# Key and value rows by residue class modulo 4: one 512-column matmul for both parts of two classes

## The diff under test

The four rows that a query needs are four consecutive rows, so there is exactly one of each residue class modulo 4. The table is laid out anew as `classes`: on its 80 partitions lie, for two classes at a time, the 20 high rows and the 20 low rows of each class, with the other class's 256 columns zero. A matrix `window` has a one in the four rows (two classes, high and low) that a query takes; one matmul of 512 columns then fetches two classes with both parts already added, and two such matmuls replace eight of 256 columns. `classes` is cleared by GpSimd and filled by eight DMAs per batch from `kvtab`. `window` comes from a row number per query, class and part (`segment_floors`, rounded in float16), which GpSimd spreads over 20 columns, TensorE transposes and VectorE compares, once for each half of the classes: six comparisons of 1024 columns in steps 2, 3, 4, 6, 7 and 8, and two of 512 columns at the start for the last four tiles of batch 0. The first two pairs still gather in the old way. The mask numbers (`neg`) are made by GpSimd and not by VectorE.

```diff
+        SPREAD_AT = {2: (1, 0), 3: (1, 1), 4: (2, 0), 6: (2, 1), 7: (3, 0), 8: (3, 1)}
...
-        onehot = a_r.put("onehot", [UE, KW, NT * P], BF16)
-        kvtab = a_r.put("kvtab", [U, NB, 2, 2 * D], F16)
+        window = a_r.put("window", [U, 2, NT * P], BF16)
+        seg_w = a_r.put("seg_w", [P, NT, 2, 2 * 2], F16)
+        floors8 = a_r.put("floors8", [P, 2 * 2 * 2], F32)
+        floors = a_r.put("floors", [P, 2 * 2 * 2], F32)
+        classes = a_r.put("classes", [U, NB, 2, 2, 2 * D], F16)
...
-            for b in range(1, NB):
-                sp.wait_ge(s_oh, b + 2)
-                at = slice(b * LQ, (b + 1) * LQ)
-                for off in range(1, KW):
-                    sp.dma_start(onehot[0:U, off, at], onehot[off:U + off, 0, at]).then_inc(s_shifted[b], 16)
+            sp.wait_ge(s_cleared, 1)
+            for b in range(NB):
+                sp.wait_ge(s_kvlo, b + 1)
+                for r in range(KW):
+                    for part in range(2):
+                        row = (r % 2 * 2 + part) * NJ
+                        sp.dma_start(classes[row:row + NJ, b, r // 2, :, r % 2 * D:(r % 2 + 1) * D],
+                                     kvtab[r:U:KW, b, part, :].rearrange("j (w d) -> j w d", w=2)).then_inc(s_table[b], 16)
...
+            pool.iota(floors8[:].rearrange("p (s r w) -> p s r w", s=2, r=2), pattern=[[-4, 2], [16 * NJ - 2, 2], [8 * NJ, 2]], base=8 * 1040 - 3,
+                      channel_multiplier=0, allow_small_or_imprecise_dtypes=True).then_inc(s_floor8, 1)
             pool.iota(jo[:], pattern=[[1, KW]], base=0, channel_multiplier=1,
                       allow_small_or_imprecise_dtypes=True).then_inc(s_jo, 1)
+            pool.wait_ge(s_floor8, 1)
+            pool.tensor_scalar(floors[:], floors8[:], 0.125, None, ALU.mult).then_inc(s_floor, 1)
+            pool.iota(jw[:], pattern=[[1, 1]], base=1040, channel_multiplier=1,
+                      allow_small_or_imprecise_dtypes=True).then_inc(s_jo, 1)
 
             pool.memset(peak_win[:], AMAX_FLOOR).then_inc(s_const, 1)
             pool.memset(peak_wout[:], AMAX_FLOOR).then_inc(s_const, 1)
+            pool.memset(classes[:].rearrange("p b s w n -> p (b s w n)").bitcast(F32), 0.0).then_inc(s_cleared, 1)
+            pool.wait_ge(s_segc, 1)
+            for off in range(KW):
+                ins = pool.tensor_scalar(neg[:, :, off], seg_c[:], float(off), NEG, ALU.is_lt, ALU.mult)
+            ins.then_inc(s_neg, 1)
...
+            def spread_floors(b):
+
+                at = slice(4, TB) if b == 0 else slice(b * TB, (b + 1) * TB)
+                n = (at.stop - at.start) * 8
+                pool.tensor_copy(seg_x[:, at.start - 4:at.stop - 4].rearrange("p n s (w j) -> p (n s w) j", w=4),
+                                 seg_w[:, at].rearrange("p n s w -> p (n s w)").unsqueeze(2).broadcast_to([P, n, NJ])
+                                 ).then_inc(s_segx, 1)
+
+            pool.wait_ge(s_segw, 1)
+            spread_floors(0)
             pool.wait_ge(s_const, 5)
             inv_std1(0, slice(0, 2))
+            spread_floors(1)
             inv_std1(1, slice(2, 4))
             inv_std1(2, slice(4, 6))
             inv_std1(3, slice(6, TB))
+            spread_floors(2)
+            spread_floors(3)
...
-            def segments_out(b):
-
-                if b == 0:
-                    pe.wait_ge(s_segc, 1)
+            def segments_out():
+
+                pe.wait_ge(s_segc, 1)
+                for n in range(4):
+                    mm = pe.transpose(bank0h[0:U, n * P:(n + 1) * P], seg_c[:, n:n + 1].broadcast_to([P, U]), ident16[:])
+                mm.then_inc(s_segp, 1)
+
+            def floors_out(dst, s, n):
+
+                return pe.transpose(dst, seg_x[:, n - 4, s, :], ident16[:])
+
+            def tail_floors_out():
+
+                pe.wait_ge(s_segx, 1)
+                for s in range(2):
+                    for t in range(4):
+                        mm = floors_out(tail_ps[:, (4 * s + t) * P:(4 * s + t + 1) * P], s, 4 + t)
+                mm.then_inc(s_segp, 1)
+
+            def batch_floors_out(b, s):
+
+                pe.wait_ge(s_segx, b + 1)
                 for t in range(TB):
-                    n = b * TB + t
-                    mm = pe.transpose(seg_ps[b][:, t * P:(t + 1) * P], seg_c[:, n:n + 1].broadcast_to([P, UE]), ident16[:])
+                    mm = floors_out(bank4h[0:U, t * P:(t + 1) * P], s, b * TB + t)
...
-                for off in range(KW):
-                    for part in range(2):
-                        mm = pe.matmul(dst[:, off * D:(off + 1) * D],
-                                       onehot[0:U, off, bass.ds(tile * P, P)], kvtab[:, b, part, col:col + D],
-                                       start=(part == 0), stop=(part == 1))
+                if u < 2:
+                    for off in range(KW):
+                        for part in range(2):
+                            mm = pe.matmul(dst[:, off * D:(off + 1) * D],
+                                           onehot[:, off, tile * P:(tile + 1) * P], kvtab[:, b, part, col:col + D],
+                                           start=(part == 0), stop=(part == 1))
+                else:
+                    for s in range(2):
+                        mm = pe.matmul(dst[:, s * 2 * D:(s + 1) * 2 * D], window[:, s, tile * P:(tile + 1) * P],
+                                       classes[:, b, s, col // D, :], start=True, stop=True)
...
-                elif u - 1 in SEG_AT:
-                    pe.wait_ge(s_oh, SEG_AT[u - 1] + 2)
+                elif u - 1 in SPREAD_AT:
+                    pe.wait_ge(s_window, window_count(*SPREAD_AT[u - 1]))
...
+                    if KV_AT[i] == 1:
+                        pe.wait_ge(s_window, window_count(0, 1))
                     pe.wait_ge(s_kvlo, KV_AT[i])
                     if KV_AT[i] == NB - 1:
                         pe.wait_ge(s_xT, i + 1)
                     project_kv(KV_AT[i])
                 if on(1):
                     gather_v(i - 1, 0)
-                if i in SEG_AT:
+                if i in SPREAD_AT:
                     pe.wait_ge(s_xT, i + 1)
-                    segments_out(SEG_AT[i])
+                    batch_floors_out(*SPREAD_AT[i])
                 if on(6):
-                    transpose_xn2(i - 6, k, (s_oh, SEG_AT[i] + 2) if i in SEG_AT else (s_xT, i + 1) if on(0) else (s_oT, i - 3))
+                    transpose_xn2(i - 6, k, (s_window, window_count(*SPREAD_AT[i])) if i in SPREAD_AT else (s_xT, i + 1) if on(0) else (s_oT, i - 3))
...
-            segments_out(0)
+            segments_out()
+            tail_floors_out()
...
-                if i > 2 and i % (TB // 2) == 1:
-                    pe.wait_ge(s_oh, i // (TB // 2) + 2)
-                    pe.wait_ge(s_shifted[i // (TB // 2)], 16 * (KW - 1))
+                if i == 3 or i > 3 and i < NP and i % (TB // 2) == 1:
+                    b = i // (TB // 2)
+                    pe.wait_ge(s_window, window_count(b, 1))
+                    pe.wait_ge(s_table[b], 16 * 2 * KW)
...
-                if i in FIRST_AT:
-                    first_onehot(FIRST_AT[i])
+                if i in SPREAD_AT:
+                    batch_window(*SPREAD_AT[i])
...
+            def segment_floors():
+
+                dve.wait_ge(s_segc, 1)
+                dve.wait_ge(s_floor, 1)
+                dve.scalar_tensor_tensor(out=seg_w[:].rearrange("p n s w -> p n (s w)"),
+                                         in0=seg_c[:].unsqueeze(2).broadcast_to([P, NT, 8]), scalar=0.25,
+                                         in1=floors[:].unsqueeze(1).broadcast_to([P, NT, 8]), op0=ALU.mult,
+                                         op1=ALU.add).then_inc(s_segw, 1)
+
             def spread_first_seg():
 
                 dve.wait_ge(s_segp, 1)
-                dve.tensor_copy(seg_b[:], seg_ps[0]).then_inc(s_segd, 1)
-
-            def first_onehot(b):
-
-                at = slice(b * LQ, (b + 1) * LQ)
-                dve.wait_ge(s_segp, b + 1)
-                dve.tensor_scalar(onehot[:, 0, at], seg_ps[b], jo[:, 0:1], None, ALU.is_equal).then_inc(s_oh, 1)
+                dve.tensor_copy(seg_b[:], bank0h[0:U, 0:4 * P]).then_inc(s_segd, 1)
+
+            def tail_window(s):
+
+                dve.wait_ge(s_segp, 2)
+                dve.tensor_scalar(window[:, s, 4 * P:TB * P], tail_ps[:, s * 4 * P:(s + 1) * 4 * P], jw[:, 0:1], None,
+                                  ALU.is_equal).then_inc(s_window, 1)
+
+            def batch_window(b, s):
+
+                dve.wait_ge(s_segp, window_count(b, s))
+                dve.tensor_scalar(window[:, s, b * LQ:(b + 1) * LQ], bank4h[0:U, :], jw[:, 0:1], None,
+                                  ALU.is_equal).then_inc(s_window, 1)
...
-            def mask_numbers():
-                dve.wait_ge(s_segc, 1)
-                for off in range(KW):
-                    ins = dve.tensor_scalar(neg[:, :, off], seg_c[:], float(off), NEG, ALU.is_lt, ALU.mult)
```

(37 more changed lines are left out.)

## The program it belongs to

```python
qh = _split_heads(q @ Wq.T)
kv = kv_src @ Wkv.T
k, v = jnp.split(kv, 2, axis=-1)
gather = seg_id[:, :, None] - jnp.arange(4)
neg_mask = gather < 0
gc = jnp.clip(gather, 0, lkv - 1)
k_sel = kh[b_idx, :, gc].transpose(0, 3, 1, 2, 4)
v_sel = vh[b_idx, :, gc].transpose(0, 3, 1, 2, 4)
scores = jnp.einsum('bhqd,bhqkd->bhqk', qh, k_sel) * SCALE
scores = jnp.where(neg_mask[:, None, :, :], neg_inf, scores)
probs = jax.nn.softmax(scores, axis=-1)
out = jnp.einsum('bhqk,bhqkd->bhqd', probs, v_sel)
...
x = x + tanh(g_xattn) * attention(layernorm(x), ctx)
x = x + tanh(g_ffn) * ffn(layernorm(x))    # ffn: 256 -> 1024 -> 256, inputs and weights rounded to integer levels
```

## Baseline

| | before |
|---|---|
| time, median of 3 runs | 302.47 us (302.2 to 303.75) |
| span of the profiled execution | 300.0 us |
| TensorE matmul busy | 283.5 us (95%) |
| VectorE busy | 269.8 us (90%) |
| ScalarE busy | 254.9 us (85%) |
| GpSimd busy | 158.5 us (53%) |

### One profiled run, no edit

The page is one execution under the profiler, slowest core; times in us unless marked ns, Lnnn a source line. Parts: engine busy times, 40 slices in busy tenths (PEclk is TensorE's granted clock), DMA queues, the critical chain, the costliest instruction groups (busy, mean ns, idle before and its releaser), DMA issues.

```text
span 300.0 us, 6240 instructions
## 1 busy us (share of the span) xinstructions
PE 283.5 (95%) x1994; PEld 220.1 (73%) x1994; DVE 269.8 (90%) x522; ACT 254.9 (85%) x518; POOL 158.5 (53%) x101
## 2 busy tenths in 40 slices
PE   6999999999999999999998989999999899999992
PEld 6777787888878888887888844444444688888882
DVE  0899999999999999999999788999997799999992
ACT  2779998799899998789876789889889699999990
POOL 2135789979989889989989202333333001111111
PEclk9999999999999999999999999999999999999999
DMA  7994112000000000000000001111111004444446
GB/s 206 331 414 134 58 39 66 2 0 3 1 0 3 1 2 0 2 0 1 3 0 2 0 3 70 70 70 70 70 70 72 0 0 73 72 70 70 70 70 140
DMA packets 7605, 17.46 MB, mean 58 GB/s; under 512 B 1414, under 2 KB 3918, under 8 KB 7198
## 3 DMA queue, kind: packets, MB, share of 16 engines
q1 hardware_dynamic: 5167, 12.80, 11.7%
q0 software_dynamic: 1008, 3.67, 8.0%
q10 hardware_dynamic: 1407, 0.69, 0.8%
HBM read 7.82 MB, written 7.86 MB: 52 GB/s over the span
## 4 chain that ended last, share of the span: by engine, by line
PE 52%; DVE 31%; POOL 5%; issue 5%; ACT 3%; DMA 2%; ACTq 0%; DVEq 0%; POOLq 0%
PE bank L1098 19%; PE bank L1065 18%; DVE prod L1171 9%; DVE bank L1177 6%; PE bank L856 5%; PE bank L836 4%; DVE xres L1226 2%; POOL vsel L366 2%; DVE xmax L1232 2%; PE bank L814 2%; POOL vsel L369 2%; DMA bin_ld<-in_L_ffn_b_in_dram 2%; DVE bn L1141 1%; DVE srec L1201 1%; DVE smax L1188 1%
## 5 line engine op out<-in xcount | busy, mean ns | idle before, releaser
L836 PE MATMUL bank<-kvtab,onehot 80*128 80x256 f16 x512 | 62.8, 273 | 2.4 <-ACT vsel L520 1.4
L366 POOL TENSOR_TENSOR vsel<-vsel,pr 128x2048 f32<-128x2048 f32 (+1 forms) x16 | 57.2, 3576 | 13.4 <-DVE pr L1207 13.4
L836 PEld LDWEIGHTS bank<-kvtab,onehot 80*128 80x128 bf16 x512 | 49.3, 98 | 12.4 <-ACT vsel L520 2.7
L716 ACT ACTIVATE hidden<-bank,bin__58,zscale 128x512 f32 x64 | 49.3, 778 | 5.0
L1065 PE MATMUL bank<-xhi,win 128*128 128x512 f16 x128 | 48.5, 379 | 0.3 <-DVE xhi L1455 0.3
L1065 PE MATMUL bank<-xlo,win 128*128 128x512 f16 x128 | 48.5, 379 | 0.1
L1529 DVE SCALAR_TENSOR_TENSOR hlo<-hq,rel_wout,hhi 128x512 f16<-128x512 int16 x64 | 45.8, 748 | 0.0
L1473 DVE TENSOR_REDUCE hmax<-hidden (+1 forms) x31 | 36.8, 1215 | 5.6 <-ACT hidden L716 5.3
L1171 DVE TENSOR_TENSOR prod<-bank,q 128x1024 f32<-128x1024 f32 x32 | 38.9, 1216 | 1.8 <-PE bank L836 1.8
L1098 PE MATMUL bank<-wout,hlo 128*128 128x256 f16 x256 | 38.4, 273 | 0.6 <-DVE hlo L1529 0.6
L1177 DVE TENSOR_REDUCE bank<-prod 128x64 f32<-128x1024 f32 x32 | 38.7, 1213 | 0.2
(11 more groups left out here) (170 smaller groups left out, 508.0 us busy)
## 6 DMA issues: line engine op xcount, KB each, us to landing
out_dram<-xres SPq DMA_DIRECT2D x7, 512.0 KB, 2.6
out_dram<-y POOLq DMA_DIRECT2D x7, 512.0 KB, 5.3
xres<-in_x_dram SPq DMA_DIRECT2D x3, 1024.0 KB, 16.8
onehot<-onehot SPq DMA_DIRECT2D x9, 160.0 KB, 2.6
xres<-in_x_dram SPq DMA_DIRECT2D x2, 512.0 KB, 7.0
win_ld<-in_L_ffn_W_in_dram SPq DMA_DIRECT2D x1, 1024.0 KB, 12.3
wout_ld<-in_L_ffn_W_out_dram SPq DMA_DIRECT2D x1, 1024.0 KB, 21.1
wkv_ld<-in_L_xattn_Wkv_dram SPq DMA_DIRECT2D x1, 512.0 KB, 5.0
```

Source lines behind the costliest of these rows:

```text
L366: pool.tensor_tensor(v3, v3, pr[k][:, 0:nt].rearrange("p t o h -> p (t o h)").unsqueeze(2) .broadcast_to([P, nt * KW * H, HD]), ALU.mult). ...
L716: act.activation(hidden[:, g, f, :], bank, ACT.Gelu, bias=bin_[:, f:f + 1], scale=zscale[:, f:f + 1]).then_inc(s_h, 1)
L836: mm = pe.matmul(dst[:, off * D:(off + 1) * D], onehot[0:U, off, bass.ds(tile * P, P)], kvtab[:, b, part, col:col + D], start=(part == 0), ...
```

## On the chip

The kernel now needs 4.8% more time.

The change makes the kernel slower: 318.5 us (median of 6 runs, 314.72 to 319.68) against 302.34 us before (median of 6, 301.76 to 303.75); ratio 1.048, 95% interval 1.044 to 1.052. The ratios and intervals of this document are estimated over fast runs (the one of 319.68 us is counted as slow), so they are not the quotients of the medians, here 1.053.

A forecast was written before the change was run, and what follows sets the result against it. From 60 us on VectorE was taken to bound the pair loop, with TensorE finishing only just in time. The sum was 302.47 - 2.0 + 2.0 + 0.4 = 302.9 us, range 300.4 to 305.8 us.

The forecast's parts named there:

- Gather matmuls halved, some 27 us less for TensorE: Gathers of all pairs but the first two: streamed columns halve, an estimated 27 us off TensorE.
- VectorE bounds the loop, so little of this reaches the end: Pair loop from 60 us on: a pair lasts as long as its VectorE work; gain at the end counted as -2.0 us.
- The best case that the prediction named, 300.6 us: Pair loop: nearly all idle time of VectorE goes and early steps shrink, 300.6 us; faster was given 0.24.
- Three more comparisons of 0.74 us on VectorE, +2.0 us: VectorE gets six batch windows of 1024 columns where it had three such comparisons: +2.0 us, all on the bounding engine.
- The wait for the comparison, +0.4 us in all, 1 us a step at worst: Steps 6 to 8: TensorE waits for VectorE's comparison before reusing the bank of transposes, counted as +0.4 us.
- the prediction's worst case: Steps 6 to 8: behind VectorE's comparison, TensorE delivers second key gather about 1 us late each; 305.5 us; slower 0.36.
- The start: Before the loop: smaller one-hot build pays for two tail windows, idle GpSimd has room to clear the tables; counted 0.

## Looking back

### Why the prediction was wrong

The prediction was 302.9 us, within 0.5% of the kernel before; the kernel took 318.5 us. The main cause of the loss is a ring of waits between TensorE and VectorE in steps 6, 7 and 8 of the pair loop (a step is one pass of it), and TensorE's clock, which fell to half behind each of these waits and made the ring longer. In these steps TensorE spreads row numbers through the bank that its transposes use, VectorE frees the bank by a comparison that stands behind the residual, a product and the softmax end, and VectorE's next product needs a key gather that TensorE has queued behind the wait. Moving these three comparisons to the head of VectorE's step, and nothing else, brought the time from 318.5 to 307.7 us.

**Gather matmuls halved, some 27 us less for TensorE: right, and sized a little high.** The gather was 62.8 us over 512 matmuls; it is 30.9 us over 112 for the pairs that changed and 8.0 us for the two that did not, so 23.9 us less. TensorE's busy time fell by only 4.5 us (283.5 to 279.0), because other matmuls took longer, above all the queries, which went from 30.5 to 39.9 us as the clock fell.

**VectorE bounds the loop, so little of this reaches the end: right.** The prediction gave it 2.0 us for the whole loop; before the window steps it brought 1.26 us (0.73 in steps 2 to 4 and 0.53 in step 5). In the kernel before with half of the gather's matmuls left out (those of the table's low part) and no windows, steps 2 to 5 won 1.2 us as well, and yet it was 0.42% slower than before (interval 0.10 to 0.74), not faster. The best case that the prediction named, 300.6 us, has no working: all of the idle time that it counted, 3.5 us, gives 301.4 us.

**Three more comparisons of 0.74 us on VectorE, +2.0 us: right in size.** A comparison took 0.74 us in both kernels, and VectorE's busy time rose by 3.2 us in all (269.8 to 273.0).

**The wait for the comparison, +0.4 us in all, 1 us a step at worst: a step that failed.** The bank was named and the ring was seen, but its price was guessed and not laid out. The comparison starts 2.7 us into VectorE's step (residual from 59.44 us on, comparison at 62.14), TensorE got there early because its gathers had become shorter (with each of them issued twice it waited 2.3 us and not 3.3), and behind the wait stood all of transposes, queries, transposes of `o` and the key gather. In the three steps VectorE waited 9.4 us for that gather. With the spreading transposes issued six times over, so that TensorE was busy through most of the wait and the clock stayed at 1.00, these waits of VectorE were 3.0 us, 1 us a step: the prediction's worst case, and not its 0.4 us, is what the ring costs at full clock.

**TensorE's clock: not in the sum at all, the step that cost most.** The prediction took durations at 2.4 GHz for granted, though by its own count TensorE was relieved of some 27 us in a loop that VectorE bounds. The granted clock was 1.00 in nearly every stretch before; after it was 0.76 and 0.81 between 60 and 100 us. It fell to 0.50 behind each of TensorE's three waits of 3.27, 3.27 and 2.29 us for the comparison, and the eight query matmuls of step 6, which lie on the ring, took 3.48 us and not 1.89 us. With the waits filled by the repeated transposes steps 6 to 8 took 33.7 us, 6.5 us above before, against 12.3 us above in the changed kernel. Of the 6.5 us, 1.1 us are a wait of VectorE for the repeated transposes themselves, so an estimated 5.4 us are lost at full clock and 6.9 us by its fall. In later steps the clock fell behind shorter waits (0.6 us at most in step 11, 1.75 us at the beginning of step 15), and there the kernel lost another 5.0 us (3.5 us in steps 9 to 15, 1.5 us after them). This loss hangs on the missing columns: with every new gather matmul issued twice, steps 9 to 15 took 62.44 us and the rest of the span 149.74 us, against 62.42 and 149.81 us before.

**The start: nearly right.** The prediction counted 0; the first product of step 2 came 0.8 us later than before. GpSimd's clearing and spreading did fit into its idle time.

So in steps 6 to 8 the loss of 12.3 us is, by the runs, about 2.0 us of comparisons, 3.0 us of waits on the ring at full clock, 6.9 us of half clock, and 0.4 us without a name. Columns alone are not the cause there: with every new gather matmul issued twice these steps still lost 8.3 us, and the time was 313.9 us. With the comparisons moved and the gathers doubled the kernel took 308.6 us at a clock of 0.994 to 0.997, 6.3 us above before. Steps 5 to 8 hold 4.7 us of that, and the three comparisons (2.0 us) and VectorE's waits for the spreading (2.2 us) name 4.2 us of it. What stays open is the small rest, and why the start lasts about 2 to 3 us longer in some executions, that traced one among them.

### What to carry to other kernels

Where a change puts one engine's hand-over in the middle of another's in-order queue, follow the ring to its end before pricing it: what stands ahead of the releasing instruction on the one queue, plus what stands behind the wait on the other until the first thing that the first engine needs. Work taken off TensorE where another engine sets the pace is not free air: look in the granted clock for what it does to the matmuls that are left. To tell a wait from the clock that falls behind it, fill the wait with harmless matmuls and time the step again, and look whether the filling itself holds the other engine up, as it did here by 1.1 us in one step.

### What the runs showed of the hardware

The clock also fell without a long wait. In step 11 of the changed kernel, at about 118 us, TensorE had just been idle for no more than about 0.6 us at a time and busy for 1.24 to 1.47 us of each 2 us, and the clock went to 0.56. With the wait of steps 6 to 8 filled by small transposes, 128 columns each, it stayed at 1.00 from 60 to 100 us, with waits of 0.93 to 1.04 us left. Leaving out half of the gather's matmuls in the kernel before made it 0.42% slower: the clock fell to 0.50 for some 2 us at about 90 us, and in its last steps behind a wait of 1.74 us.
